# Moving the evictions of the sorted expert product on ScalarE: behind the softmax of the next pair of heads, ahead of the long exponential

### What does this kernel compute?

```
x = x + xattn0(layernorm(x), ctx)        # 1 head of 256, 1601 keys           (stage A)
x = x + switchhead(layernorm(x))         # 8 heads, causal, 8 value and 8 output experts a head (stage B)
x = x + xattn1(layernorm(x), ctx, mask)  # 16 heads of 16                     (stage C)
x = x + moe(layernorm(x))                # 32 experts, top 8                  (stage D)
```

```
# A: probs = softmax((x Wq + bq)(ctx Wk + bk)^T / 16); out = probs (ctx Wv + bv)
# B: per head h: gate = sigmoid(x w_gate[h]), sel = argmax over 8 experts, gm = one_hot(sel) * gate
#    values = sum_e gm[e] * (x value_experts[e, h])         attn = softmax(causal(q k^T / 8))
#    out_h  = attn values;  result = sum_h sum_e gm[e] * (out_h output_experts[e, h])
```

### What does the change do?

Five edits, all in ScalarE's stream, which has 1231 rows before and after. The streams of the other engines keep their order; only line numbers differ.

```
@@ attention_a(b), ScalarE @@
                     if i < NT:
-                        if b and i == 1:
-                            read_blocks(PAIRS * b - 2, 5)
                         act.wait_ge(bias, T + 2)
                         if b and i == 1:
+                            read_blocks(PAIRS * b - 2, 5)
                             act.wait_ge(added, 2 * NT * (PAIRS * b - 2))
...
                     if b and i == 0:
-                        read_blocks(PAIRS * b - 2, 3)
                         read_blocks(PAIRS * b - 2, 4)
@@ attention_b(b), ScalarE @@
                         read_blocks(Q - 1, 0)
-                        read_blocks(Q - 1, 1)
                     if more:
                         probabilities(b, p + 1, 1)
                     if behind:
-                        read_blocks(Q - 1, 2)
-                    if behind and more:
-                        read_blocks(Q - 1, 3)
-                        read_blocks(Q - 1, 4)
+                        for c in range(1, 4):
+                            read_blocks(Q - 1, c)
                     if more:
                         probabilities(b, p + 1, 2)
                     if behind and more:
-                        read_blocks(Q - 1, 5)
+                        for c in range(4, CHUNKS):
+                            read_blocks(Q - 1, c)
```

More of the change, by code:

```diff
@@ L1377, in attention_a @@
                     if i < NT:
+                        act.wait_ge(bias, T + 2)
                         if b and i == 1:
                             read_blocks(PAIRS * b - 2, 5)
-                        act.wait_ge(bias, T + 2)
-                        if b and i == 1:
                             act.wait_ge(added, 2 * NT * (PAIRS * b - 2))
```

### What did one profiled run look like?

The page is one execution under the profiler, slowest core; times in us unless marked ns, Lnnn a source line. Parts: engine busy times, 40 slices in busy tenths (PEclk is TensorE's granted clock), DMA queues, the critical chain, the costliest instruction groups (busy, mean ns, idle before and its releaser), DMA issues. The chain is left out here.

```text
span 2063.6 us, 29289 instructions
## 1 busy us (share of the span) xinstructions
PE 1900.1 (92%) x10024; PEld 1008.8 (49%) x10024; DVE 1241.6 (60%) x2514; ACT 980.4 (48%) x1899; POOL 751.0 (36%) x702
## 2 busy tenths in 40 slices
PE   8989898999899998899989999999999999986993
PEld 5666445744475446646643333433433343335772
DVE  5423753366535663388777777778777777742332
ACT  3412243224422343221138888778877977951220
POOL 4221335225532453111044233326433621426674
PEclk9999999999999999999999999999999999987997
DMA  8841147217621464422236383345345532114987
GB/s 286 221 169 64 49 153 243 70 29 221 199 99 48 141 207 159 159 48 78 32 98 124 103 245 78 83 96 153 84 82 138 119 58 40 57 58 160 300 177 166
DMA packets 166028, 262.87 MB, mean 127 GB/s; under 512 B 46983, under 2 KB 105173, under 8 KB 164600
## 3 DMA queue, kind: packets, MB, share of 16 engines
q1 hardware_dynamic: 121208, 179.21, 32.1%
q0 software_dynamic: 26624, 47.18, 9.1%
q10 hardware_dynamic: 18048, 34.61, 4.6%
HBM read 165.92 MB, written 104.44 MB: 131 GB/s over the span
## 5 line engine op out<-in xcount | busy, mean ns | idle before, releaser
L2672 ACT ACTIVATE d_prob<-ps 128x512 f32<-128x512 f32 (+1 forms) x832 | 473.6, 597 | 153.1 <-PE ps L2522 152.4
L2699 DVE CUSTOM_DVE_ANT_0 ps<-ps,maskN 128x801 f32<-128x801 f32 x480 | 467.5, 1015 | 122.9 <-PE ps L2492 122.7
L1114 PE MATMUL ps<-vx_or_keys,b_xT 128*128 128x512 f32 x512 | 244.5, 605 | 7.8 <-DVE val_or_prob L1579 7.4
L2534 PE MATMUL ps<-d_prob,vaug 128*32 128x512 f32 (+1 forms) x1664 | 225.9, 609 | 0.3 <-ACT d_prob L2672 0.3
L2521 PE MATMUL ps<-maskT,identb 128*128 128x512 bf16 (+1 forms) x498 | 191.7, 385 | 3.8 <-POOL maskT L2396 1.9
L266 POOL DMA_INDIRECT table<-xr,slot x128 | 128.1, 1000 | 168.4 <-PE ps L2522 130.7
L2668 ACT CAST ps<-maskT 128x512 f32<-128x512 bf16 (+1 forms) x310 | 185.5, 598 | 0.0
L733 POOL DMA_INDIRECT val_or_prob<-sorted_out,oxB x96 | 98.7, 1028 | 186.7 <-DVE xx L1688 114.0
L1579 DVE TENSOR_TENSOR val_or_prob<-ps,b_gm 128x512 f32<-128x512 f32 x128 | 88.3, 690 | 97.5 <-PE ps L1114 97.4
L1413 ACT ACTIVATE prob_or_gate<-ps,b_mx 128x512 f32<-128x512 f32 (+3 forms) x128 | 66.1, 525 | 152.5 <-DVE b_mx L1570 145.4
L716 POOL DMA_INDIRECT sorted_in<-oxB x96 | 95.6, 996 | 116.7 <-issue 57.1
(11 more groups left out here) (357 smaller groups left out, 3156.1 us busy)
## 6 DMA issues: line engine op xcount, KB each, us to landing
sorted_out<-og_or_pT ACTq DMA_DIRECT2D x55, 512.0 KB, 3.1
oxB<-in_B_ox SPq DMA_DIRECT2D x264, 64.0 KB
c_rawT<-in_maskT SPq DMA_DIRECT2D x24, 512.0 KB
vx_or_keys<-k_parts SPq DMA_DIRECT2D x60, 200.1 KB, 7.2
k_parts<-x_k SPq DMA_DIRECT2D x16, 600.4 KB
table<-xr POOLq DMA_DIRECT2D x16, 578.0 KB
e_buf<-table SPq DMA_DIRECT2D x32, 289.0 KB, 3.7
oxB<-sorted_in SPq DMA_DIRECT2D x12, 704.0 KB, 6.3
```

The lines of the kernel that those rows point to most:

```text
L1114: mm = pe.matmul(ps[:, bank, :], xTB[:, c, t * P:(t + 1) * P], vxB[:, c, h, :], start=c == 0, stop=c == NC - 1)
L2534: mm = pe.matmul(ps[VW * h:VW * (h + 1), ACC, :], vaug[0:w, G % 2, i, h, :], prob[0:w, T % 2, h, :], start=i == 0, stop=i == NKT - 1)
L2672: nc.scalar.activation(prob[0:w, T % 2, h, :], ps[0:w, BANKS[GH * T + h], :], ACT.Exp, scale=SCALE_C).then_inc(exped, 1)
L2699: v.tensor_tensor_reduce(banks, banks, maskN[:, t, MO[half]:MO[half] + w], 1.0, -3.0e38, ALU.add, ALU.max, mp[:, t, h, half:half + 1]).the ...
```

### How fast was the old version?

| | us |
|---|---|
| median of three executions | 2065.59 |
| the profiled execution's own time | 2065.59 |
| its span on the core | 2063.6 |
| TensorE busy | 1900.1 (92%) |
| VectorE busy | 1241.6 (60%) |
| ScalarE busy | 980.4 (48%) |
| GpSimd busy | 751.0 (36%) |
| line 1443, the copies of the chunks | 66 into og_or_pT from 271.2 to 801.5 us, 6 more up to 860.6 us |
| a pair with another behind it | 32.93 from product 0 to product 0 (461.54, 494.46, 527.40 us) |

### What was predicted before the run?

TensorE, busy 92% of the span, was taken as the bound. Waits of 7.5 (middle pairs), 7.9 and 10.2 us, 25.6 together, plus 6 of clock add 31.6 to 2065.59: 2097 us, range 2083 to 2113.

### What happened to the run time?

Slower: a run takes 1.7% more time than it did.

The changed kernel takes 2102.1 us (median, 2095.84 to 2106.86) against 2065.51 us before (2065.4 to 2068.55) on the same chip: a ratio of 1.0172, with a 95% interval of 1.0143 to 1.0200. The forecast was 2097 us in a range of 2083 to 2113. The profiled execution has a span of 2098.5 us and a time of its own of 2100.42 us, 34.8 us more than that of before (2065.59). So the change costs 31 to 37 us by the three medians, where the sum said 31.6. Two of the forecast's rivals gave 2091 and 2090 us (only the waits; middle pairs free); of all its executions timed, the shortest took 2094.13, so both are out.

What follows compares the result with a forecast made beforehand.

Steps and rivals of the forecast that it cites:

- the sum: Whole kernel: 25.6 us of TensorE waits plus 6 us of slow clock, 31.6 us slower.
- only the waits: Rival: the new waits cost their length and the clock stays as it was, 2091 us; chance 0.10.
- middle pairs free: Rival: middle pairs lose nothing, only the last-pair edits and the clock cost, 2090 us; chance 0.07.
- Part 1, product 2: Middle pairs, copy 1 behind the first softmax part's exponentials: product 2 starts 1.40 us later.
- Part 2, product 5: Middle pairs, copy 4 behind the second softmax part's exponentials: product 5 starts 0.30 us later than the shift alone gives.
- The cover of the last pairs: Last pairs: TensorE's existing wait for sorted rows swallows the preceding pair's delay; without it 5 us more.
- Part 3: Copy 3 ahead of the first long exponential, three times: exponential later by 3.0 and twice 2.45 us, 7.9 us.
- The clock: Slow clock behind the three long idles ahead of line 829's transposes: 2 us each, 6 us.
- Part 4: Copy 5 behind the second maximum's wait, three times: 2.79 us twice and 4.6 at sequence 2, 10.2 us.
- for the shorter waits: New TensorE waits other than the three long idles ahead of line 829: no slow-clock cost, priced at nothing.
- the clock falls behind most of the new waits: Rival: slow clock costs 3.4 us at each of six last-pair waits, 20 instead of 6, 2111 us; chance 0.14.
- the last pairs lose nothing: Rival: the long exponential can run as before, so only middle pairs lose, 2073 us; chance 0.06.

Runs made afterwards that it cites:

- the kernel with this part alone: Kernel before with only copy 3 moved ahead of the first long exponential, three times: 2081.58 us against 2068.17, ratio 1.0058.

### Why the forecast held, step by step

- **Part 1, product 2.** 1.40 us forecast, 1.27 to 1.35 measured in eight pairs. The chain was right: the maxima end, 0.04 us later the exponentials start, 1.81 us later the copy, and TensorE 0.05 behind its end. I had given both handovers some hundredths too much.
- **Part 2, product 5.** This step failed: 0.30 us forecast, none measured. I took 1.09 us for the two exponentials from the distance of the first one's start to the start of the last copy. But that copy was waiting for product 5, not for them. In after the copy queued behind them starts 522.21 - 521.30 = 0.91 us after the first. With 0.91 the working gives 0.12, and the unit ahead of product 5 covers what is left of it: it ended 0.07 us behind copy 4.
- **Copy 3 and its buffer.** Missed: 1.1 and 0.9 us at Q = 1 and 9. For part 3 I had looked at the landing of copy 1's DMA; for the middle pairs, where copy 1 moves later and copy 3 hardly does, I had not.
- **The cover of the last pairs.** Right in kind, too small in size: 5.0 us forecast, 6.6 measured without the slow stretch. I had the landing stand still against the start of the pair before, and counted only that pair's new wait as hidden. In the first of them the pair before starts its products 4.45 us later (307.39 against 302.94), but the load of the rows is issued only 3.3 us later (320.54 against 317.24), since the sixth scatter waits 0.93 instead of 2.07 us. It also landed 0.4 us sooner (6.3 against 6.7). So all of the wait of 2.5 us was gone, more than the 1.34 that the pair's own new wait covers.
- **Part 3.** 7.9 us of waits forecast; 8.5 in after, 7.9 in the kernel with this part alone. The clock: 6 us forecast, 4.8 and 4.4 measured. The clock was already low at 340 us in before, and at 565 us too, which lowered the price, as assumed.
- **Part 4.** 10.2 us of waits forecast, 9.7 measured. Copy 5 at sequence 2 moved by 4.60 us as computed, GpSimd's normalisation by 4.15, since the DMA landed a little sooner. Line 870 waited 2.04 us, not some 4, because TensorE came to it late itself, by the 2.79 us of the bank and 1.7 of slow clock. The clock is the step that failed: nothing forecast "for the shorter waits", 5.0 us measured. The row behind it was read rightly: behind the wait of 2.37 us the clock did stay at 1.00, as the window of before shows. What was wrong was to take one such place for the rule.
- **Sum.** 25.6 us of waits and 6 of clock. After shows 24.3 of waits (10.7 + 2.0 - 6.6 + 8.5 + 9.7), 8.3 of clock (9.8 behind the new waits, less the 1.5 of the slow stretch that is gone), and 2.2 in places that are the same in both. The misses have opposite signs: the cover, product 5 and part 3's clock came 5.6 us lower, the clock of part 4 and copy 3's buffer 7.0 us higher. That 31.6 lies so close is partly luck.

The rival "the clock falls behind most of the new waits", with a chance of 0.14, came half true: it fell behind all six long waits of after, but at 1.6 to 1.7 us each where it said 3.4, and one of the six was covered by the wait of line 870. The Trainium skill, "TensorE: Matmul & The Clock Gate", HAM oscillation, warns that gaps which come again bring the slow clock back again. The traces agree for most of the waits of 2.6 us and more. They show none behind the eight waits of 1.27 us, and mixed cases between.

The rival in which the middle pairs lose nothing is out (1.0056 with the interval above 1), as is the one in which the last pairs lose nothing (1.0058 and 1.0064).

### What carries over to other kernels?

In an order written by hand, ask at each place which of two things comes last, and work out only the difference to the one that takes its place: such differences, from single rows, gave 25.6 us, and about 24 us stay when the clock's share is filled. Read a duration from a place where the next instruction was held by nothing else; the distance to a successor that waited for a third engine is too long. Price each new idle of TensorE that is like those here (2.6 to 3.3 us) at its length plus one to two microseconds of clock, leave the range open for shorter ones, and look at the buffers of every copy that moves later, not only at the one that waits for it now. A wait that swallows a delay can be shortened by the same edit, through an engine that the edit does not touch: here GpSimd's scatters.

### What was not expected of the hardware?

- A wait of 2.62 us ahead of line 848 was followed by a granted clock of 0.50 in eleven of twelve cases, and cost 1.6 to 3 us more; in after, none of the eight waits of 1.27 us was. Between them the length did not decide: a low clock stood behind 2.04 us of line 870 in after, none behind its 2.37 us in before.
- A scatter of GpSimd waited 2.07 us for an earlier scatter to land in before, and 0.92 to 1.26 us in three kernels in which only copies of ScalarE, with their DMAs, had moved.
- A DMA of a copied chunk, with nothing changed about it, landed after 5.2 us at 278.56 and after 3.6 or 4.2 elsewhere; the loads of sorted rows landed after 6.3, 6.7, 6.9 and 7.7 us in five traces. With waits of 1 to 2.5 us behind these landings, an edit of this kernel could be priced no closer than a microsecond or two in each.
- Keeping TensorE busy with unread matmuls gave back some 7 of 32 us, without any wait getting shorter.
